# A graph network kernel: an edge index built inside the expert stage, experts with one PSUM bank per inner layer, attention masks stored once and reloaded, weighted sums in fewer passes

### Which function is being tuned?

```python
# first network's experts (E = 6, top 2)
h1 = relu(einsum('bsd,edh->bseh', features, expert_w1) + expert_b1)
h2 = relu(einsum('bseh,ehf->bsef', h1, expert_w2) + expert_b2)
expert_out = einsum('bsef,efo->bseo', h2, expert_w3) + expert_b3

# second network: for each of the three layers, over 50000 edges
scores = einsum('ehd,egd->ehg', Q[src], K[tgt]) / sqrt(DH)      # H = 4, DH = 64
attn = softmax(scores, axis=-1)
msg = einsum('ehg,egd->ehd', attn, V[tgt]).reshape(-1, HID) + Ee[et]
m = segment_sum(msg @ Wo.T + bo, src, num_segments=n_nodes)
```

### Which lines change?

- The second network's `index_edges` no longer runs at the start. `index_parts` gives its instructions as generators, and `Between` puts some of them between the instructions of the first network's experts: up to 6 steps after each expert on VectorE, one for each pair on ScalarE from the fourth pair on, up to 2 on TensorE. A number that a step yields is the earliest gap (expert number over all pairs) for the next one. The loops of this stage are written out, and 13 row buffers serve where there were 26.
- The first two layers of each expert have one PSUM bank each where they had two.
- The 0/1 matrices `here` are computed in attention layer 0 only and written to DRAM there; layers 1 and 2 load them, in place of the ranks spread to all partitions.
- The first weighted block lies beside the fourth value, and one matmul of 320 columns takes both; two of 256 follow. ScalarE makes 14 weighted pieces for a pair where it made 16, and GpSimd makes the other two in one more instruction.

Cut to its core ("+" lines of `index_parts` that stand unchanged in `index_edges` are mostly left out):

```diff
+class Between:
+
+
+    def __init__(self, program, most):
+        self.program, self.most, self.not_before = program, most, 0
+
+    def fill(self, gap):
+        for _ in range(self.most):
+            if gap < self.not_before:
+                return
+            self.not_before = next(self.program, LATER) or 0
+
+    def finish(self):
+        for _ in self.program:
+            pass
+
+
+LATER = 1 << 20
+def index_parts(nc, g, o, r, rows_, key, shift, pick_shift, pick_mask, counts=None, cumulated=None):
+
+
+
+    bits = key[:, :].bitcast(I32)
...
+    pr = r.psum("pr", [P, CUT, P])
+    pp = r.psum("pp", [P, CUT, P])
+    po = pp[:, 0, 0:3]
+    pl = r.psum("pl", [P, CUT, P]) if o.topped else None
...
+        for t in range(NT):
+            if t >= len(rows_):
+                pool.wait_ge(counted, t - len(rows_) + 1)
+            pool.indirect_dma_start(out=rows_[t % len(rows_)], out_offset=None, in_=o.nodes[:, :],
+                                    in_offset=bass.IndirectOffsetOnAxis(ap=where[:, 0, t:t + 1], axis=0)).then_inc(rows_in[t // PAIRS], 16)
...
+    def tensor(pe):
+        pe.wait_ge(rank_ready, 1)
+        for c in range(CUT):
+            mm = pe.transpose(pr[:, c, 0:ORDERED], rank[0:ORDERED, c * P:(c + 1) * P], g.ident[0:ORDERED, 0:ORDERED])
+        mm.then_inc(turned, 1)
+        yield
...
+    def scalar(act):
+        act.wait_ge(seg_ready, 1)
+        act.activation(rec[:, :, 2], seg[:, :], ACT.Copy)
+        yield
+        act.wait_ge(rank_ready, 1)
+        act.activation(rec[:, :, 1], rank[:, :], ACT.Copy)
+        yield
+        act.wait_ge(kinds_ready, 1)
+        for j in range(o.rec - 3):
+            act.activation(rec[:, :, 3 + j], kind[:, j, :], ACT.Identity, bias=offs[:, 1 + j:2 + j])
+            yield
+        act.wait_ge(order_ready, 1)
+        act.activation(rec[:, :, 0], order[:, :], ACT.Copy).then_inc(rec_ready, 1)
...
+        link(dve.tensor_tensor(ex, ex, new, ALU.add))
+        yield 0
+        yield 13
+        dve.wait_ge(summed, 1)
+        link(dve.tensor_copy(offs[:, :], po))
...
+        dve.wait_ge(firsts_in, 16)
+        for t in range(NT):
+            ins = dve.scalar_tensor_tensor(out=lesser[:, :], in0=part_first[:, :], scalar=nval[:, t:t + 1], in1=keep[:, 0:ORDERED],
+                                           op0=ALU.is_le, op1=ALU.mult, accum_out=parts[:, t:t + 1]).then_inc(lessened, 1)
+            dve.wait_ge(lessened, t + 1)
+            yield 0
+        link(dve.tensor_scalar(home, parts, -1.0, 0.0, ALU.add, ALU.max))
+        yield 0
+        dve.tensor_copy(where[:, 0, :], home).then_inc(part_ready, 1)
+
+        yield 20
...
+        yield 26
+        for t in range(NT):
+            if t % PAIRS == 0:
+                dve.wait_ge(rows_in[t // PAIRS], 16 * PAIRS)
+            row = rows_[t % len(rows_)]
+            dve.scalar_tensor_tensor(out=row, in0=row, scalar=nval[:, t:t + 1], in1=keep[:, :],
+                                     op0=ALU.is_le, op1=ALU.mult, accum_out=seen[:, t:t + 1]).then_inc(counted, 1)
+            yield 26 if t < 12 else 32
...
+        yield 44
+        dve.wait_ge(nrec_in, 16 * NT)
+        link(dve.tensor_tensor(present, nrec[:, :, 2], nval, ALU.is_equal))
...
+    return Parts(gpsimd, sync, tensor, scalar, vector)
...
-    with Room(nc, "ex") as r:
+    with Room(nc, "ex") as r, Room(nc, "ix_o1") as q:
         rw1 = r.sbuf("rw1", [P, KD, P])
...
         pr = r.psum("pr", [P, 512])
-        p1, p2, p3 = ([r.psum(f"p{j}{s}", [P, KD, PW]) for s in range(2)] for j in (1, 2, 3))
+        p1, p2 = (r.psum(f"p{j}", [P, KD, PW]) for j in (1, 2))
+        p3 = [r.psum(f"p3{s}", [P, KD, PW]) for s in range(2)]
+        spare = g.ut[:, :, :].rearrange("p k n -> p (k n)")
+        ix = index_parts(nc, g, g.o1, q, [spare[:, t * SORT_W:(t + 1) * SORT_W] for t in range(PAIRS)], g.key1, SHIFT1, 2, 4095, g.counts, g.cumulated)
         loaded, passed = r.sem("loaded"), r.sem("passed")
...
                     sp.dma_start(dst, src).then_inc(loaded, 16)
+                ix.sync(sp)
                 sp.wait_ge(loaded, 160)
+
+            @block.gpsimd
+            def _(pool):
+                ix.gpsimd(pool)
...
                             pe.wait_ge(x[need], n + 3)
-                        pe.wait_ge(x[free], n + 1)
+                        pe.wait_ge(x[free], n + 2)
                         for c in range(KD):
...
                         if s < E:
-                            layer(s, s, p1[s % 2], w1, xt[:, slot, :, :], None, "l1", "h1_ready")
+                            layer(s, s, p1, w1, xt[:, slot, :, :], None, "l1", "h1_ready")
                         if s == 0:
...
                         if 0 <= s - 1 < E:
-                            layer(s, s - 1, p2[(s - 1) % 2], w2, h1[:, (s - 1) % 2, :, :], "h1_ready", "l2", "h2_ready")
+                            layer(s, s - 1, p2, w2, h1[:, (s - 1) % 2, :, :], "h1_ready", "l2", "h2_ready")
                         if s == 2:
...
                             last(s - 2)
-
-                pair_steps(pe, step, 1, 0)
+                    between.fill(i)
+
+                between = Between(ix.tensor(pe), 2)
+                between.not_before = 1
+                for n in range(-1, PAIRS):
+                    step(n, n % 2)
+                between.finish()
...
                         for c in range(KD):
-                            ins = act.activation(h[:, e % 2, c, :], p[e % 2][:, c, :], ACT.Relu, bias=b[:, e * KD + c:e * KD + c + 1])
+                            ins = act.activation(h[:, e % 2, c, :], p[:, c, :], ACT.Relu, bias=b[:, e * KD + c:e * KD + c + 1])
                         ins.then_inc(x[out], 1)
...
                             act.activation(wt[:, :], pt[0:E, 0, :], ACT.Copy).then_inc(m["wt_ready"], 1)
-
-                pair_steps(act, step, 1, 0)
+                        if i >= 3:
+                            between.fill(i)
+
+                between = Between(ix.scalar(act), 1)
+                for n in range(-1, PAIRS):
+                    step(n, n % 2)
+                between.finish()
...
                         ins.then_inc(x["combined"], 1)
+                        between.fill(n)
                         dve.wait_ge(x["combined"], n + 3)
-                pair_steps(dve, step, 1, 0)
+                between = Between(ix.vector(dve), 6)
+                for n in range(-1, PAIRS):
+                    step(n, n % 2)
+                between.finish()
...
     FETCH, WINDOW, ASK, SHOW, LOOK, WEIGH, ADD, KEEP, STORE = 6, 3, 3, 2, 1, 3, 5, 6, 7
+    first_layer = l == 0
     with Room(nc, f"at{l}") as r:
         pick = r.sbuf("pick", [P, 4, 4], I32)
-        kv = r.sbuf("kv", [P, RING, 2, KV])
+        kv = r.sbuf("kv", [P, RING, 2, KV + D])
         qw = r.sbuf("qw", [P, 4, 2, D])
-        spread = r.sbuf("spread", [P, 2, 4 * P])
-        here = r.sbuf("here", [P, 2, 4 * P])
+        spread = r.sbuf("spread", [P, 2, 4 * P]) if first_layer else None
+        here = r.sbuf("here", [P, 4, 4 * P])
         same = r.sbuf("same", [P, 4, 4, P])
...
         att = r.sbuf("att", [P, 2, 4 * HG, G1])
-        wv = r.sbuf("wv", [P, 4, 2, G1, D])
+        wv = r.sbuf("wv", [P, 4, 2, G1 - 1, D])
         new = r.sbuf("new", [P, 2, 2, SUM1])
...
                          "weighted_a", "weighted_p", "totalled", "kept"],
-                 {"pick": 4, "kv": RING, "qw": 4, "spread": 2, "new": 2})
+                 {"pick": 4, "kv": RING, "qw": 4, "spread": 2, "here": 4, "mask": 4, "new": 2})
         passed, passed_sp, set_up = r.sem("passed"), r.sem("passed_sp"), r.sem("set_up")
...
                     sp.dma_start(pick[:, c // 2, :], o.pick[:, ds(first_tile, 4)]).then_inc(e.dmas["pick"][c // 2], 16)
-                    e.done(sp, "shown", four(i, b, FETCH), 2, passed_sp)
-                    sp.dma_start(spread[:, c // 2 % 2, :], to_all(o.ranks[ds(first_tile * P, 4 * P)], 4 * P)).then_inc(e.dmas["spread"][c // 2 % 2], 16)
+                    if first_layer:
+                        e.done(sp, "shown", four(i, b, FETCH), 2, passed_sp)
+                        sp.dma_start(spread[:, c // 2 % 2, :], to_all(o.ranks[ds(first_tile * P, 4 * P)], 4 * P)).then_inc(e.dmas["spread"][c // 2 % 2], 16)
+                    else:
+                        e.done(sp, "looked", n + FETCH + 1, 8, passed_sp)
+                        sp.dma_start(here[:, c // 2, :], g.masks[ds(four(i, b, FETCH) * P, P), :]).then_inc(e.dmas["here"][c // 2], 16)
+
+                def keep_mask(n, i, b):
+                    e.done(sp, "shown", four(i, b, 0), 0, passed_sp)
+                    sp.dma_start(g.masks[ds(four(i, b, 0) * P, P), :], here[:, b // 2 % 4, :]).then_inc(e.dmas["mask"][b // 2 % 4], 16)
...
                         fetch(n, i, b)
+                    if first_layer and exists(n, 0, EP) and b % 2 == 0:
+                        keep_mask(n, i, b)
                     if exists(n, WINDOW, EP):
...
                     sp.wait_ge(e.dmas["new"][c], EP // 2 * 16)
```

(77 more changed lines are left out.)

399 lines of the change are left out of this document (249 added, 150 removed).

### Where does the old version spend its time?

One profiled execution on the slowest core, in us unless ns is written; L12 is line 12 of the kernel. 1 busy time (PEld: TensorE's weight loads), 2 busy tenths in 40 slices (PEclk: granted clock), 3 DMA queues, 4 the chain that ended last, 5 costly groups with the idle time before them and its releaser, 6 DMA issues. The chain is left out here.

```text
span 6729.1 us, 105786 instructions
## 1 busy us (share of the span) xinstructions
PE 4938.0 (73%) x21591; PEld 3825.1 (57%) x21591; DVE 4665.2 (69%) x7999; ACT 3716.0 (55%) x12626; POOL 3035.8 (45%) x3027
## 2 busy tenths in 40 slices
PE   0104654898970799689999779999878999977747
PEld 0003343555650688477777557777647777755536
DVE  5733388567764333499999579999759999954444
ACT  0002166233320233199999459999829999953223
POOL 0144677555533000266666446666546666640000
PEclk9998876789885899899999889999989999988779
DMA  2211211788861000288888458888648888840000
GB/s 78 66 54 44 81 39 20 221 239 243 252 200 43 29 0 0 98 246 262 263 262 263 134 178 263 261 264 262 209 115 250 261 264 262 263 128 8 3 16 19
DMA packets 758521, 1036.62 MB, mean 154 GB/s; under 512 B 160849, under 2 KB 615878, under 8 KB 758110
## 3 DMA queue, kind: packets, MB, share of 16 engines
q1 hardware_dynamic: 575938, 589.96, 29.0%
q0 software_dynamic: 129056, 389.87, 20.7%
q10 hardware_dynamic: 53312, 54.60, 2.3%
HBM read 720.59 MB, written 311.85 MB: 153 GB/s over the span
## 5 line engine op out<-in xcount | busy, mean ns | idle before, releaser
L2285 ACT ACTIVATE at_wv<-at_kv,at_att 128x64 f32<-128x64 f32 x9408 | 2337.2, 344 | 6.7 <-DVE at_att L2365 6.7
L2267 PE MATMUL at_pm<-at_wv,at_same 128*128 128x256 f32 x7056 | 1785.6, 389 | 0.0
L2223 POOL DMA_INDIRECT at_kv<-kvrows,at_pick x1176 | 1135.8, 966 | 910.8 <-PE at_pm L2267 635.1
L2267 PEld LDWEIGHTS at_pm<-at_wv,at_same 128*128 128x128 f32 x7056 | 1254.9, 191 | 121.5
L2330 DVE TENSOR_TENSOR at_qk<-at_pq,at_kv 128x1536 f32<-128x1536 f32 x588 | 1031.4, 1754 | 15.0 <-PE at_pq L2254 14.8
L2336 DVE TENSOR_REDUCE at_own<-at_qk 128x24 f32<-128x1536 f32 x588 | 1032.5, 1756 | 10.3
L2254 PE MATMUL at_pq<-at_qw,at_here 128*128 128x256 f32 x2352 | 624.5, 389 | 94.0 <-DMA at_qw<-places 66.9
L2265 PEld LDWEIGHTS at_pm<-at_kv,at_same 128*128 128x128 f32 x2352 | 401.1, 190 | 469.3 <-issue 199.6
L2232 POOL TENSOR_TENSOR at_wv<-at_kv,at_att 128x512 f32<-128x512 f32 x588 | 623.5, 1061 | 50.1 <-DVE at_att L2365 38.5
L2265 PE MATMUL at_pm<-at_kv,at_same 128*128 128x64 f32 x2352 | 437.7, 268 | 218.8 <-ACT at_new L2305 212.8
L2254 PEld LDWEIGHTS at_pq<-at_qw,at_here 128*128 128x128 f32 x2352 | 455.0, 195 | 171.1 <-issue 105.9
(11 more groups left out here) (645 smaller groups left out, 7960.6 us busy)
## 6 DMA issues: line engine op xcount, KB each, us to landing
o_sums<-at_new SPq DMA_DIRECT2D x588, 320.0 KB
at_qw<-places SPq DMA_DIRECT2D x1176, 128.0 KB
at_spread<-o_ranks SPq DMA_DIRECT2D x294, 256.0 KB
o_sums<-ga_new ACTq DMA_DIRECT2D x196, 272.0 KB
g_ut<-places SPq DMA_DIRECT2D x392, 132.0 KB
ga_spread<-o_ranks SPq DMA_DIRECT2D x98, 256.0 KB
at_kv<-kvrows,at_pick POOLq DMA_INDIRECT x1176
kvrows<-np_kvo SPq DMA_DIRECT2D x26, 448.0 KB, 2.6
```

The lines of the kernel that those rows point to most:

```text
L2223: pool.indirect_dma_start(out=kv[:, c, t, :], out_offset=None, in_=g.kvrows[:, :], in_offset=bass.IndirectOffsetOnAxis(ap=pick[:, c // 2, ...
L2267: mm = pe.matmul(p[:, 0:D], picks, wv[:, c % 4, t, h, :], start=(h == 0), stop=(h == G1 - 1))
L2285: ins = act.activation(wv[:, c % 4, t, h, s * DG:(s + 1) * DG], kv[:, c, t, (G1 + h) * DG:(G1 + h + 1) * DG], ACT.Copy, scale=att[:, c // ...
```

### What were the times without the change?

| | |
|---|---|
| time, median of 3 | 6731.18 us (6727.03 to 6736.4) |
| profiled execution | 6730.91 us, span 6729.1 us |
| mean granted clock of TensorE | 0.902 |
| busy PE / DVE / ACT / POOL | 73% / 69% / 55% / 45% of the span |
| DMA | 1036.62 MB, mean 154 GB/s |

### What did the forecast say?

It took the start as index-bound, the experts as TensorE-bound and attention as ScalarE-bound, with VectorE leading layers 1 and 2 afterwards. 134 - 20 + 118 = 232 us saved gave 6499 us, predicted as 6500 us, range 6440 to 6570.

### Faster or slower?

Faster: a run takes 2.8% less time than it did.

The changed kernel takes 6540.06 us (median of 4 runs, 6536.39 to 6558.03), the kernel before in the same comparison 6732.6 us (6727.03 to 6736.4): a ratio of 0.972, 95% interval 0.9704 to 0.9737, so 2.8% faster. The forecast was 6500 us in a range of 6440 to 6570.

The account below looks back on a forecast made before the run.

Parts of the forecast that it names:

- the second index call leaving the start: Start of the kernel: the second index call, alone on the chip from 397.8 to 531.4 us, leaves the path, saving about 134 us.
- The experts hid it: Experts: TensorE sets the pace, so most of the moved index work hides; 20 us put back.
- the bank's wait: Experts: with one PSUM bank, each pair's second expert waits for the first's two activations, some 1 us in 13 pairs.
- Layers 1 and 2: Attention layers 1 and 2: VectorE then leads at about 4.2 us instead of 4.50 us a pair, gaining 118 us.
- The gaps of VectorE's own chain: Attention layers 1 and 2: VectorE's 4.14 us busy for a pair becomes about 4.2 us with its gaps.
- the matrix: Attention layers 1 and 2: no longer computing it takes 0.24 us a pair off VectorE's 4.38 us busy.
- Bytes on DMA: Attention: DMA share rises from 0.87 to 0.93; a least trusted term that may hold layers 1 and 2 near 4.35 us.
- GpSimd's additional instruction: Attention layers 1 and 2: the other least trusted term, which may hold them near 4.35 us a pair.
- Layer 0: Attention layer 0: keeps its VectorE work and writes the matrices, 11% more bytes on queues 0.87 busy; nothing counted.

### Why was the prediction right on the whole and wrong in the attention layers?

**The main cause of the 2.8% is the second index call leaving the start.** The prediction gave it 134 us. The first normalization starts 138.3 us earlier. With the call put back alone, everything else as changed, the kernel takes 6680 us against 6540 us, and the call is worth 128.4 us of the start; the other 9.9 us came with the rewritten index code, which the prediction hadn't seen. The call was a chain of small VectorE steps and waits for gathers, with TensorE idle.

**The experts hid it, as forecast.** The forecast was that the stage, TensorE busy 197 of 200 us and VectorE 31%, would take the work at 20 us. The stage grew by 10.9 us and the way to the next one by 2.1 us. With the index work taken out again the stage was only 1.1 us shorter; the remaining 9.8 us belong to the one PSUM bank for each inner layer and the written-out loops. The forecast named the bank's wait (the second expert of each pair waits for the first one's activations, 1 us in 13 pairs), and the trace has it 12 times, 0.6 us each on TensorE and 0.7 us on its weight loads.

**Layers 1 and 2: mechanism right, size off.** The step read: ScalarE is full before; with 14 pieces instead of 16, and the 0/1 matrix no longer computed, a pair falls from 4.50 us to VectorE's 4.14 us busy and 4.2 us with its gaps, which is 118 us for two layers. Measured were 80.2 us. VectorE did become the engine that leads: in the middle of layer 1 it idles only between its own instructions. But a pair took 4.30 us there, 4.18 us of them busy (729.20 of 750 us), so two terms were mis-sized. The gaps of VectorE's own chain were taken as 0.06 us and are 0.12 us, as they were before (4.50 us a pair, 4.38 us busy): 0.06 x 392 = 24 us. And the matrix was taken off with its whole duration, 0.24 us a pair, but VectorE's records overlap, as the timeline of the kernel before shows:

```profile
4306.73 0.48 DVE L2315 TENSOR_SCALAR at_here<-at_spread,g_lane 128x512 f32<-128x512 f32 x1
4307.12 1.75 DVE L2330 TENSOR_TENSOR at_qk<-at_pq,at_kv 128x1536 f32<-128x1536 f32 x1
```

The next instruction starts 0.39 us after the matrix instruction, which is needed once for two pairs, so taking it out is worth 0.20 us: 0.04 x 392 = 16 us. Bytes on DMA, on which the forecast put its doubt, are not the limit there: with a tenth fewer of them the layers stayed at 831 us. Nor is GpSimd's additional instruction, the other doubt: GpSimd is busy 584 of 750 us there. SyncE is close behind VectorE: it waits 0 of 750 us in layer 1 and 14.8 of 750 us in layer 2, and both layers take 831 us.

**The two parts needed each other.** ScalarE and VectorE were both within 3% of full in the attention layers before. Fewer pieces alone made a layer 11 us shorter (VectorE then 98% busy), kept matrices alone 4 us (ScalarE then 800 of 800 us busy), both together 40 us.

**Layer 0 is the step that failed.** The forecast said that it writes the matrices, 11% more bytes on queues already 0.87 busy, and counted nothing. The layer lost 28.5 us. With the stores left out it took 859.9 us instead of 900.0 us: the stores cost 40 us and ate the 11 us that the fewer pieces gain there. What the forecast left out is the engine that issues them. SyncE issues eight transfers for two pairs, and with the store nine, one after the other from a list, with the waits and the address arithmetic that they need. Its waits in 2800 to 3600 us (line, whom it waited for: total us, times, longest), first with the stores left out, then in the changed kernel:

```profile
SPq L358 <- DVE at_here L2466: 39.4, 64, 2.2
SPq L358 <- ACT at_new L2456: 17.1, 6, 4.5
```

```profile
SPq L358 <- DVE at_here L2473: 0.5, 1, 0.5
```

With the stores SyncE hardly waits for anything, neither for an engine nor for the landing of a transfer, so the others go at its pace. In 2900 to 3500 us its list takes 4.67 us for a pair, and no gap between two of its instructions is over 0.14 us; without the stores it took 4.23 us and waited for the rest of 4.44 us. Of the 0.44 us more, the instructions of the store are 0.33 us (0.66 us for two pairs). Another 0.10 us are two reads for each pair, with which SyncE fetches the place of the query rows from SBUF: 0.37 us each instead of 0.32 us. How late SyncE is can be seen on the copies of sums; the changed kernel's timeline in layer 0:

```profile
3204.72 0.70 ACT L2461 ACTIVATE at_new<-at_pm 128x640 f32<-128x640 f32 x1 [1.93 <-DMA o_sums<-at_new]
...
3209.80 0.41 SPq L2345 DMA_DIRECT2D o_sums<-at_new  x1
...
3214.20 0.70 ACT L2461 ACTIVATE at_new<-at_pm 128x640 f32<-128x640 f32 x1 [1.37 <-DMA o_sums<-at_new]
```

The first copy is done at 3205.42 us. Its store is issued 4.4 us later, and the copy of two pairs later, which needs the same buffer, starts only when that store has landed.

Two other parts look full there. The first is DMA, which moved 281 GB/s at a share of 0.92. With an eighth of the stored bytes and as many transfers it was 262 GB/s and 0.89, as much as without the stores (263 GB/s, 0.86), and the layer still took 880.8 us, with SyncE waiting 2.0 of 800 us: its list took 4.58 us a pair, the reads were back at 0.32 us, and the time of the store's own instructions stayed. So the bytes cost about half of the 40 us, and the traces show them in SyncE's reads. Why the reads grow is open: in layer 1 they took 0.36 us at 274 and at 248 GB/s alike. And no run gave the stores to another engine's list with all their bytes, which would separate the two fully.

The second is VectorE, busy 780 of 800 us. The following lines of the changed kernel's timeline in layer 0 (start, duration) show how:

```profile
3211.98 1.05 POOL L2384 TENSOR_TENSOR at_wv<-at_kv,at_att 128x512 f32<-128x512 f32 x1
...
3212.19 1.14 DVE L2473 TENSOR_SCALAR at_here<-at_spread,g_lane 128x512 f32<-128x512 f32 x1
```

The matrix instruction, 0.48 us alone, here takes 1.14 us and ends 0.30 us behind GpSimd's. In 57 of 98 cases it met GpSimd's work so and took 1.06 us on average; in layer 0 of the kernel before it met it in 6. That seems to account for the layer: 57 x 0.58 = 33 us. It doesn't. When the instruction was cut to 16 columns and one operand put into PSUM, it took 0.16 us each time, VectorE was busy only 728 of 800 us, and the layer took 897 us. VectorE has slack with the stores in, and the wait for GpSimd only used it up.

**Not forecast: 16 us.** The first network's attention was 6.9 us shorter, the stretches between the layers 3.1 us, the stretch to the experts 0.5 us and the end 5.7 us. The edit's intent does not touch them, and I have not followed them up.

The total forecast, 6500 us, was 40 us low: 38 us too much in layers 1 and 2 and 28.5 us too little cost in layer 0, less 7 us in the experts, 4 us at the start and 16 us elsewhere. That the time stayed inside the range is in part luck: without the 16 us that nobody forecast and no run explains it would have been 6556 us, 14 us from its upper end.

### What carries over to other kernels?

A serial chain of small steps can cost next to nothing between the instructions of a stage that another engine holds: here 128 us of it went in for 1 us. Where two engines are both within some per cent of full, cutting one gains only up to the other; price both cuts together, and take the second engine's own gaps from the trace before. Storing a result to spare the recomputation is a trade that has to be priced in the pass that writes it: here 80 us gained in two layers with both parts, of which the store took 40 us back in the first. Price it on the engine that issues the transfer, too: the page gives no busy share for SyncE, but its waits are in the view of waits, and a list that no longer waits is at its limit. An engine that looks busy may be waiting inside an instruction: look whether one group's mean has grown.

### What did the hardware show beyond what was expected?

- A VectorE instruction that meets a GpSimd tensor instruction waits it out whole, inside its own duration. On 16 columns with both inputs in SBUF, it took 0.17 us alone; where it met one, it ended 0.04 to 0.05 us behind GpSimd's 1.05 us instruction, whether it had started 0.03 or 0.86 us into it. Only in the last 0.04 us of GpSimd's instruction did it pass unhindered (2 cases). The Trainium skill, page "SBUF — State Buffer", section "Who interferes with whom", says that a VectorE instruction with two SBUF inputs contends with a GpSimd instruction that reads SBUF. The runs agree: with one of the two inputs in PSUM the instruction took 157 to 171 ns in every case.
- The 128x512 compare by tensor_scalar, one tensor input in SBUF, waits as well: 0.48 us alone, 1.06 us on average when it met GpSimd. The same section has tensor_scalar among the instructions that can take the port pair shared with GpSimd; the trace agrees in that it waits.
- SyncE can be the limit of a stage although issuing fills little of its time. In layer 0 of the changed kernel the transfers' own records (0.34 us for a window of query rows, 0.41 us for a store of sums, 0.52 us for the gather list) sum to 1.7 us of the 4.67 us of a pair; the rest is reads, address arithmetic, waits already met and the 0.04 us between two instructions.
- In layer 0 five kernels with the whole store moved 281 to 282 GB/s at a DMA share of 0.92, whether VectorE was 91% or 97% busy. All went at the pace of SyncE's list, so this is what that pace asks for and no measured limit of DMA.
- ScalarE's small activations can end later without coming less often: 708 ns on average in layer 1 of the kernel with 16 pieces and loaded matrices, 341 ns in the kernel before, one start every 0.24 us in both.
